# Turning attention and y by transposing DMA instead of TensorE, in an attention and mixture kernel

**Profile.** How to read it: one execution, slowest core, us unless ns; L and a number is a source line. 1 busy time by engine, 2 the same in 40 slices (tenths; PEclk the granted TensorE clock), 3 DMA queues, 4 the chain that set the end, 5 groups by cost and what they waited for, 6 DMA issues and landing times.

```text
span 223.0 us, 3443 instructions
## 1 busy us (share of the span) xinstructions
PE 213.7 (96%) x1254; PEld 110.6 (50%) x1254; DVE 147.9 (66%) x391; ACT 85.0 (38%) x157; POOL 55.2 (25%) x55
## 2 busy tenths in 40 slices
PE   6979999899999999999999999999999999999994
PEld 2338954334446445544446445544446445544443
DVE  3557789988656489866655489875854489762422
ACT  3278965455473112235474211415364102312100
POOL 2160591944900025100710024300630022000000
PEclk9999999999999999999999999999999999999999
DMA  7999000700050404300050313200000120000022
GB/s 171 388 422 376 13 1 3 284 3 0 0 188 0 185 6 165 119 3 0 0 188 3 129 59 94 94 0 0 0 0 0 71 118 0 4 0 0 0 96 95
DMA packets 3756, 18.27 MB, mean 82 GB/s; under 512 B 672, under 2 KB 928, under 8 KB 1952
## 3 DMA queue, kind: packets, MB, share of 16 engines
q1 hardware_dynamic: 3312, 14.96, 18.3%
q10 hardware_dynamic: 432, 3.15, 3.4%
HBM read 13.91 MB, written 4.19 MB: 81 GB/s over the span
## 4 chain that ended last, share of the span: by engine, by line
PE 77%; DVE 10%; DMA 4%; POOL 4%; ACT 2%; issue 1%; SPq 1%; ACTq 0%
PE big L241 21%; PE big L242 21%; PE big L243 21%; PE turned L296 5%; DMA xT_sb<-in_xT 4%; PE small L241 2%; PE small L243 2%; PE small L242 2%; DVE y L654 1%; DVE stats L620 1%; POOL wexp_lo L815 1%; DVE base L680 1%; POOL ctx_lo L810 1%; POOL rstd L830 1%; DVE attnT_lo L609 1%
## 5 line engine op out<-in xcount | busy, mean ns | idle before, releaser
L830 POOL TENSOR_TENSOR rstd<-var,minus_half 128x1 f32<-128x1 f32 x16 | 10.8, 673 | 75.3 <-DVE var L650 75.3
L241 PE MATMUL big<-attnT_hi,xT_hi 128*128 128x512 f16 (+2 forms) x96 | 28.1, 308 | 0.1
L242 PE MATMUL big<-attnT_lo,xT_hi 128*128 128x512 f16 (+2 forms) x96 | 28.1, 308 | 0.0
L243 PE MATMUL big<-attnT_hi,xT_lo 128*128 128x512 f16 (+2 forms) x96 | 28.1, 308 | 0.0
L485 ACT ACTIVATE yT_hi<-turned 128x512 f16<-128x512 f32 x16 | 9.5, 595 | 44.7 <-PE turned L296 44.7
L241 PE MATMUL big<-yT_hi,wup_hi 128*128 128x512 f16 x64 | 24.3, 379 | 0.3 <-DVE logits L660 0.3
L242 PE MATMUL big<-yT_lo,wup_hi 128*128 128x512 f16 x64 | 24.3, 379 | 0.0
L243 PE MATMUL big<-yT_hi,wup_lo 128*128 128x512 f16 x64 | 24.3, 379 | 0.0
L241 PE MATMUL big<-wdown_hi,hT_hi 128*128 128x512 f16 (+1 forms) x64 | 23.8, 372 | 0.0
L242 PE MATMUL big<-wdown_lo,hT_hi 128*128 128x512 f16 (+1 forms) x64 | 23.8, 372 | 0.0
L243 PE MATMUL big<-wdown_hi,hT_lo 128*128 128x512 f16 (+1 forms) x64 | 23.8, 372 | 0.0
(11 more groups left out here) (125 smaller groups left out, 404.9 us busy)
## 6 DMA issues: line engine op xcount, KB each, us to landing
x_sb<-in_x SPq DMA_DIRECT2D x4, 1024.0 KB, 4.9
xT_sb<-in_xT SPq DMA_DIRECT2D x4, 1024.0 KB, 5.8
out<-out_sb ACTq DMA_DIRECT2D x3, 1024.0 KB, 3.9
ctx_sb<-in_ctxT SPq DMA_DIRECT2D x4, 512.0 KB, 4.3
wexp<-in_Wexpert SPq DMA_DIRECT2D x1, 1024.0 KB, 8.1
wup<-in_WupT SPq DMA_DIRECT2D x1, 1024.0 KB, 10.4
wdown<-in_WdownT SPq DMA_DIRECT2D x1, 1024.0 KB, 12.4
out<-out_sb SPq DMA_DIRECT2D x3, 256.0 KB, 2.5
```

The source lines that it names most:

```text
L241: pe.matmul(bank_out, lhs_hi(k), rhs_hi(k), start=(k == 0), stop=False)
L242: pe.matmul(bank_out, lhs_hi(k), rhs_lo(k), start=False, stop=False)
L243: mm = pe.matmul(bank_out, lhs_lo(k), rhs_hi(k), start=False, stop=(k == n - 1))
L830: nc.gpsimd.tensor_tensor(rstd2[:, t:t + 1], var2[:, t:t + 1], minus_half[:, 0:1], ALU.pow).then_inc(rstd2_ready, 1)
```

**Timings so far.**

| | before |
|---|---|
| median of 3 runs | 225.28 us (224.68 to 227.38) |
| profiled execution: time, span | 225.12 us, 223.0 us |
| TensorE busy | 213.7 us (96%), 1254 matmuls |
| VectorE busy | 147.9 us (66%) |
| ScalarE busy | 85.0 us (38%) |
| GpSimd busy | 55.2 us (25%) |
| granted TensorE clock, mean | 0.999 |
| chain that ended last, by engine | PE 77%, DVE 10%, DMA 4%, POOL 4%, ACT 2% |

**Reference program.**

```python
query  = ctx @ Wq.T + bq;  key = ctx @ Wk.T + bk          # 512 x 128
attention = softmax(query @ key.T)                         # 512 x 512
x = x + layernorm(x) @ attention.T
y = layernorm(x)
logits = y @ W_gate.T                                      # 8 experts, top 2
shared = relu(y @ W_up.T) @ W_down.T
moe = sum(softmax(top2(logits))) * (y @ W_expert)
out = x + shared + moe
```

**Modification.** From the second batch on, attention is scaled and split into high and low halves before it is turned: `attn` holds both halves in fp16, side by side, and SyncE starts one transposing DMA for each tile of 128 x 1024. y is treated in the same way in all batches: ScalarE normalises and rounds, VectorE makes the low half, one DMA per tile turns both. The first batch's attention is still turned by TensorE. The -1/D that centred attention is gone; instead ScalarE adds the row's shift (minus mean times inverse deviation) to x2 after the residual. The eight PSUM banks become four low and four high ones. The loop is unrolled. On TensorE, projection and energies of the next batch stand inside the mix, and the gates of four tiles stand together:

```diff
-                mix(b, 0, first)
-                mix(b, 1, first)
-                mix(b, 2, first)
-                turn_y(b, 0)
-                mix(b, 3, first)
-                turn_y(b, 1)
-                expert(b, 0, first, last)
-                turn_y(b, 2)
-                expert(b, 1, first, last)
-                turn_y(b, 3)
-                expert(b, 2, first, last)
...
+            for b in (1, 2):
+                mix(b, (0, 1))
+                project(b + 1)
+                mix(b, (2, 3))
+                energies(b + 1)
+                expert(b, (0, 1, 2))
+                gates(b)
+                up(b)
+                expert(b, (3,))
...
+            mix(3, (0, 1, 2, 3))
+            down(2, (2, 3))
+            expert(3, (0, 1, 2))
+            gates(3)
+            up(3)
+            expert(3, (3,))
+            down(3, (0, 1, 2, 3))
```

SyncE, the new transfers and their order (the stores of all batches are on SyncE now too):

```diff
+            def turn_attn(b):
+                sp.wait_ge(mix_ready, b * LT)
+                for m in range(KT):
+                    sp.wait_ge(attn_split, (b - 1) * KT + m + 1)
+                    sp.dma_start_transpose(attnT[:, :, m * P:(m + 1) * P], attn[:, m, :]).then_inc(attnT_in, 16)
+            def turn_y(b):
+                if b >= 1:
+                    sp.wait_ge(expert_ready, b * LT)
+                for t in range(LT):
+                    sp.wait_ge(y_split, b * LT + t + 1)
+                    sp.dma_start_transpose(yT[:, :, t * P:(t + 1) * P], y_hl[:, t, :]).then_inc(yT_in[t], 16)
...
+            for b in range(B):
+                turn_y(b)
+                if b + 1 < B:
+                    load_x(b + 1)
+                    if b + 2 < B:
+                        load_ctx(b + 2)
+                    turn_attn(b + 1)
+                    if b + 2 < B:
+                        load_xT(b + 2)
+                store(b)
```

ScalarE and VectorE, a tile of y and the row shift:

```diff
+            def norm(b, t):
+                n = b * LT + t
+                act.wait_ge(shift2_ready, n + 1)
...
+                nc.scalar.activation(y[:, t % 2, :], x2[:, t, :], ACT.Identity, bias=shift2[:, b, t:t + 1],
+                                     scale=rstd2[:, b, t:t + 1]).then_inc(y_ready, 1)
...
+                nc.scalar.copy(y_hl[:, t, 0:D], y[:, t % 2, :]).then_inc(y_hi_ready, 1)
+            def shift_x2(b, t):
+                act.wait_ge(shift1_ready, b + 1)
+                nc.scalar.activation(x2[:, t, :], x2[:, t, :], ACT.Identity, bias=shift1[:, b, t:t + 1]).then_inc(x2_shifted, 1)
...
+            def y_low(b, t):
+                dve.wait_ge(y_hi_ready, b * LT + t + 1)
+                nc.vector.tensor_tensor(y_hl[:, t, D:2 * D], y[:, t % 2, :], y_hl[:, t, 0:D],
+                                        ALU.subtract).then_inc(y_split, 1)
...
+                    residual(b, 0)
+                    residual(b, 1)
+                    y_low(b, 0)
+                    if b + 1 < B:
+                        qk_low(b + 1)
+                    y_low(b, 1)
+                    residual(b, 2)
+                residual(b, 3)
+                if b + 1 < B:
+                    maxima(b + 1, 0)
+                    y_low(b, 2)
+                    maxima(b + 1, 1)
+                    maxima(b + 1, 2)
+                    y_low(b, 3)
```

More of the change, by code:

```diff
@@ L44, in build @@
     A_SCALE = float(D)
-    assert D == L and H == P and E == 8
+    assert D == L and H == P and E == 8 and B == 4 and LT == 4 and CT == 2
     es = ExitStack()
@@ L63, in build @@
         xT_lo = sb("xT_lo", [P, KT, L], PART)
-        ctx_sb = sb("ctx_sb", [P, CT, L])
+        ctx_sb = [sb(f"ctx_sb{i}", [P, CT, L]) for i in range(2)]
         ctx_hi = sb("ctx_hi", [P, CT, L], PART)
@@ L123, in build @@
[L123 to L136, removed]
@@ new lines, in build @@
+        shift1 = sb("shift1", [P, B, LT])
+        stats2 = sb("stats2", [P, B, LT, 6])
+        mean_var2 = sb("mean_var2", [P, B, LT, 2])
+        var2 = sb("var2", [P, B, LT])
+        rstd2 = sb("rstd2", [P, B, LT])
+        shift2 = sb("shift2", [P, B, LT])
+        logits = sb("logits", [P, B, LT, E])
+        top = sb("top", [P, B, LT, 8])
+        top_diff = sb("top_diff", [P, B, LT, 2])
+        top_exp = sb("top_exp", [P, B, LT, 2])
+        top_sum = sb("top_sum", [P, B, LT])
+        top_inv = sb("top_inv", [P, B, LT])
@@ new lines, in build @@
+        top_prob = sb("top_prob", [P, B, LT, 2])
+        route = sb("route", [P, B, LT])
+        big = [bank(f"big{i}") for i in range(8)]
+        ctx_in = [sem(f"ctx_in{i}") for i in range(2)]
+        x_in, xT_in = sem("x_in"), sem("xT_in")
+        wqk_in, bias_in, wgate_in = sem("wqk_in"), sem("bias_in"), sem("wgate_in")
+        wup_in, wexp_in, wdown_in = sem("wup_in"), sem("wexp_in"), sem("wdown_in")
+        out_stored = [sem(f"out_stored{t}") for t in range(LT)]
+        zeros_ready, constants_ready = sem("zeros_ready"), sem("constants_ready")
@@ L165, in proj_bank, with low, high, down_parts @@
         def proj_bank(b, i):
[L167 to L181, removed]
+            return big[i] if b == 0 else big[4 + i]
+        def low(t):
+            return big[t]
+        def high(t):
+            return big[4 + t]
+        gate_bank = big[3]
         halves = (slice(0, KT // 2), slice(KT // 2, KT))
+        def down_parts(b, t):
+            if b == B - 1 and t == LT - 1:
+                return (slice(0, D // 2), high(t)), (slice(D // 2, D), low(0))
+            return ((slice(0, D), high(t)),)
         block = es.enter_context(nc.Block())
[L187 to L192, removed]
         @block.sync
@@ L202, in _, with store @@
+            def store(b):
+                for t in range(LT):
+                    for h, (cols, _) in enumerate(down_parts(b, t)):
+                        sp.wait_ge(out_ready, b * LT + t + h + 1)
+                        sp.dma_start(out[b, :, t, cols], base[:, t, cols]).then_inc(out_stored[t], 16)
+            load_ctx(0)
             sp.dma_start(wqk[:], WqkT).then_inc(wqk_in, 16)
             sp.dma_start(bias[:], bqk).then_inc(bias_in, 16)
-            sp.dma_start(x_sb[:], x[0]).then_inc(x_in, 16)
@@ L205, in _ @@
-            sp.dma_start(xT_sb[:], xT[0]).then_inc(xT_in, 16)
+            load_xT(0)
             load_ctx(1)
+            load_x(0)
             sp.dma_start(wexp[:], Wexpert).then_inc(wexp_in, 16)
-            sp.dma_start(wgate[:], WgateT).then_inc(wexp_in, 16)
+            sp.dma_start(wgate[:], WgateT).then_inc(wgate_in, 16)
             sp.dma_start(wup[:], WupT).then_inc(wup_in, 16)
+            load_xT(1)
             sp.dma_start(wdown[:], WdownT).then_inc(wdown_in, 16)
[L212 to L226, removed]
@@ L244, in product, with project, energies @@
                 return mm
-            def project(b, which=(0, 1)):
+            def project(b):
                 pe.wait_ge(ctx_split, b * CT + CT)
-                for i in which:
+                for i in range(2):
+                    if b == 1:
+                        pe.wait_ge(turned_split, i + 1)
+                    else:
+                        pe.wait_ge(out_ready, (b - 2) * LT + i + 1)
                     product(proj_bank(b, i)[:], lambda c: wqk_hi[:, c, i, :], lambda c: wqk_lo[:, c, i, :],
                             lambda c: ctx_hi[:, c, :], lambda c: ctx_lo[:, c, :], CT).then_inc(proj_ready, 1)
[L253 to L260, removed]
+            def energies(b):
+                pe.wait_ge(qk_split, b * 2 + 2)
+                for m in range(KT):
+                    if b == 1:
+                        pe.wait_ge(turned_split, m + 1)
+                    else:
+                        pe.wait_ge(out_ready, (b - 2) * LT + m + 1)
                     rows = slice(m * P, m * P + P)
-                    product(energy_bank(b, m)[:], lambda k: qk_hi[:, 0, rows], lambda k: qk_lo[:, 0, rows],
+                    product(high(m)[:], lambda k: qk_hi[:, 0, rows], lambda k: qk_lo[:, 0, rows],
                             lambda k: qk_hi[:, 1, :], lambda k: qk_lo[:, 1, :], 1).then_inc(energy_ready, 1)
@@ L284, in energies_first @@
                     rows = slice(m * P, m * P + P)
-                    pe.matmul(energy_bank(0, m)[:], qk_hi[:, 0, rows], qk_hi[:, 1, :], start=True, stop=False)
+                    pe.matmul(high(m)[:], qk_hi[:, 0, rows], qk_hi[:, 1, :], start=True, stop=False)
                 pe.wait_ge(qk_split, 2)
@@ L288, in energies_first, with turn_first @@
                     rows = slice(m * P, m * P + P)
-                    pe.matmul(energy_bank(0, m)[:], qk_hi[:, 0, rows], qk_lo[:, 1, :], start=False, stop=False)
-                    pe.matmul(energy_bank(0, m)[:], qk_lo[:, 0, rows], qk_hi[:, 1, :],
+                    pe.matmul(high(m)[:], qk_hi[:, 0, rows], qk_lo[:, 1, :], start=False, stop=False)
+                    pe.matmul(high(m)[:], qk_lo[:, 0, rows], qk_hi[:, 1, :],
                               start=False, stop=True).then_inc(energy_ready, 1)
-            def turn(n, src):
+            def turn_first(m):
+                pe.wait_ge(attn_ready, m + 1)
@@ L295, in turn @@
```

(328 more changed lines are left out.)

540 lines of the change are left out of this document (224 added, 316 removed).

**Predicted.** TensorE was taken to bound the kernel: 28 turns at 0.44 us, 12.3 us, bring 225.1 us to about 213 us; about 3 us of waiting for y led to 215.5 us, between 210 and 225 us.

**Effect.** Change in run time: -3.8%.

| | before | after |
|---|---|---|
| median | 224.98 us (4 runs, 224.62 to 227.38) | 217.11 us (4 runs, 216.09 to 217.66) |
| profiled execution: time, span | 225.12 us, 223.0 us | 216.09 us, 214.2 us |
| TensorE busy, not busy | 213.7 us, 9.3 us | 202.6 us, 11.6 us |

The ratio is 0.9623, with a 95% interval of 0.9547 to 0.970: faster by 3.8%. The last two lines of the table are the balance of the two spans: TensorE has 11.1 us less to do and stands still 2.3 us longer, which makes the 8.8 us between them.

The account below looks back on a forecast made before the run.

Parts of the forecast that it names:

- What bounds the kernel: TensorE's gapless matmul stream sets the end; 28 of 32 turns leave it at 0.44 us each, 12.3 us in all.
- The pace of a batch: From the second batch on, the repeating period on TensorE falls from 51.1 us to near 47.6 us.
- The wait for y: TensorE waits for y before the gates, 0 to 2 us each batch, a little more on the first: about 3 us.
- VectorE as no limit: VectorE, busy 66% before, takes the weight splits of the first batch without becoming the limit.
- The way to slower: Transposing transfers hold the queue 6 us each, TensorE waits about 7 us in four batches: about 241 us; slower had 0.14.

**Why the prediction held, and where its sum was off.**

The forecast was 215.5 us, in a range of 210 to 225, faster; measured were 217.11 us against 224.98 us. Its sum took the turns off TensorE (a turn is the transposing of a tile of 128 x 512 in four blocks) and added about 3 us of waiting for the turned y.

**What bounds the kernel: right.** The main cause of the gain is that 28 turns left TensorE's stream, which sets the end. At the 0.44 us that each had in the stream before, that is 12.3 us. Two runs show it from both sides. With 28 such turns put back as extra work, while the turns by DMA stayed, the changed kernel took 228.57 us, 11.5 us more. With these 28 turns cut to one block of four in the kernel before, in its old order and with its loop, it took 218.35 us instead of 225.11 us; the three blocks left out make 9.2 us by the same price, so 2.4 us of it were not gained there, in part because a gate product behind a short turn then waits for VectorE's split.

**The pace of a batch: right.** A period of 47.6 us from one batch to the next was forecast; it is 47.42 us, where it was 51.1 us.

**The wait for y: the size too small, the place and the cause wrong.** The forecast set some 5 to 6 us for a tile's way over VectorE, GpSimd and ScalarE (the rows that it names show only the 0.75 and the 0.6 us in that sum), left 4 to 5 us for the transfer, and put 0 to 2 us of wait on every batch, about 3 us in all. The way is right: the second tile of the last batch took 5.5 us of it, from 162.87 to 168.35 us. The transfer takes 3.0 us, and the two middle batches have no such wait. The first batch waits 0.8 us in all. The last batch alone waits 4.6 us, so that all waits for y make 5.5 us, and not because of the way or the transfer: its first tile of y was ready at 165.4 us, and SyncE issued its turn at 174.45 us. SyncE stood at the stores of the third batch, whose last two down products had been moved behind the last batch's mix. The step that failed is that the tile's way was counted over the engines only, ending in "then a transfer"; the list of the engine that issues the transfer, and what stands there ahead of it, was not read. With these two stores moved behind the turns the kernel took 210.13 us, 7.0 us less.

**A cost that was not in the sum: the clock.** Behind the wait TensorE's granted clock is 0.52 (the level of 1.2 GHz), after 4.6 us in which it stood still, and seven matmuls take 1.4 us more than at full pace. The sum had no term for that. With matmuls of zeros in the same wait the granted clock stayed at 1.00 with the same transfers in flight, and the median was 215.95 us, against 217.11 us. The Trainium skill, "TensorE: Matmul & The Clock Gate", in its Part 1 on the clock gate, gives 1.2 GHz for an idle array and 426.7 ns from start to start for 512 columns at that level; the trace agrees, with 0.43 us.

The loss is not the same in every execution: the profiled one, with a mean granted clock of 0.992, is the fastest of the four, and in the other three the clock is 0.984 and the span 1.0 to 1.5 us longer. With that fits that the moved stores gained 7.0 us by the medians, but 6.1 us by the profiled spans: the 4.6 us of the wait and 1.4 us of slow matmuls. That the other three lost it in the same stretch is not shown; the trace is of the one execution.

**The balance: in part luck.** By the two profiled executions TensorE's busy time fell by 11.1 us; 12.3 us of turns less 1.4 us of slow matmuls make 10.9 us. Its idle time rose by 2.3 us. Of that the waits for y are 5.5 us; all other idle time fell from 9.3 to 6.1 us, above all because the waits of 1.8 and 1.5 us that the kernel before had ahead of its turns in the first batch are gone. So the waits for y and the slow matmuls together cost 6.9 us where the forecast had 3 us, and 3.2 us that it did not count came off elsewhere. The two errors nearly cancel, and the forecast time was nearer than its steps deserve. Without the wait and the slow matmuls the change is worth 15 us, more than the 12.3 us of the sum.

**VectorE as no limit: nearly right.** The forecast let VectorE, busy 66% before, take over the splits of the up and down weights without becoming the limit. In the first batch TensorE waits 1.2 us, until 57.5 us, for a low half that VectorE makes ahead of the down products, and the chain of waits goes back from there over the weight splits and the row shift. After the kernel's first microseconds it is TensorE's only wait for VectorE itself.

**The way to slower: not seen.** It needed 6 us of the queue for each turn by DMA, and about 7 us of wait in every batch. A turn of y takes SyncE 1.23 to 1.34 us to issue and lands after 3.0 to 3.5 us.

What stays open: whether the projection and energies inside the mix are needed to cover the transfers, and what the row shift on ScalarE and the unrolled loop do by themselves. None of these was run alone, so the 3.2 us that came off elsewhere are not divided among them.

**What to carry to other kernels.**

When work moves from an engine to a DMA, read the list of the engine that issues it like that of any other: a transfer whose data are ready waits for whatever stands ahead of it there, and a reordering elsewhere (here two down products set behind the next mix) can make that late. Where one engine's stream is without gaps, what is taken off it is worth its pace in the stream (0.44 us a turn), as long as nothing else then ends last. A new gap in it costs its length, and may cost slow matmuls behind it: the gap of 4.6 us did, the one of 1.2 us in the first batch did not (granted clock 1.00 behind it).

**What the runs showed of the hardware.**

- A DMA that turns 128 x 1024 fp16 from SBUF to SBUF (256 KB) occupied the issuing engine's queue for 1.23 to 1.34 us and landed after 3.0 to 3.5 us where no load stood ahead of it, near the 2.5 us of a plain store of that size. While the four of the last batch followed one another, the DMA engines were full (share 1.01) at 191 GB/s. The Trainium skill, "DMA: Bandwidth & Descriptors", section "Latency and other measured facts", gives 261 GB/s, measured on one kernel, for transposing DMAs with a non-contiguous middle dimension, and 350 to 400 GB/s for the contiguous case; what was measured here is less.
- TensorE's granted clock fell to 0.52 over the first 2.9 us behind 4.6 us of standing still; with zeros multiplied in that time it stayed at 1.00.
